# Pairing the score groups of two attentions in a software-pipelined decoder, with new instruction orders on every engine

## What was changed

The lists of all five engines are put in another order, and the tables of bank users follow. On TensorE `sa_scores(1, 1)` is followed by `ca_scores(0, -1)`, and `sa_scores(0, 2)` by `ca_scores(1, -1)`. Before, `ca_scores(1, -1)` and `sa_scores(0, 2)` stood alone and `sa_scores(1, 2)` was followed by `ca_scores(0, 0)`. Several groups work on another item of the pipeline than before. The copies out of PSUM are shared out anew: `ca_output_copy(1)`, `sa_output_copy(1)` and `value_copy(0)` go from ScalarE to VectorE, `query_copy(0)` and `ca_output_copy(0)` from VectorE to ScalarE, which leaves ScalarE eight such copies of 512 columns an item (nine before) and VectorE four (three before). The functions that do the work are unchanged; the copies of the keys and the masks have the keys permuted in both kernels. In the diff the line `if live(n, k):` that stands ahead of each call is left out.

```diff
 pj = banks[6:8]
-s_users = ((0, masked_done[1], 2),
-            (1, masked_done[3], 2))
-cs_users = ((1, cmasked_done[3], -1),
-            (0, cmasked_done[1], 0))
-pv_users = (("sa_outputs0", oT_ready[0], 1),
-            ("sa_outputs1", oT_ready[1], 1))
-cpv_users = (("sa_turn", sa.tnT_ready, 2),
-            ("ca_turn", ca.tnT_ready, 0),
+s_users = ((1, masked_done[3], 1),
+            (0, masked_done[1], 2))
+cs_users = ((0, cmasked_done[1], -1),
+            (1, cmasked_done[3], -1))
+pv_users = (("sa_outputs1", oT_ready[1], 0),
+            ("sa_outputs0", oT_ready[0], 1))
+cpv_users = (("ca_outputs1", coT_ready[1], -3),
+            ("sa_turn", sa.tnT_ready, 2),
             ("ca_outputs0", coT_ready[0], -2),
             ("ff_turn", ff.tnT_ready, -3),
-            ("ca_outputs1", coT_ready[1], -2))
-pj_users = ((("sa_project", sa_out, 0),
+            ("ca_turn", ca.tnT_ready, 0))
+pj_users = ((("value0", v_ready[0], 1),
+            ("sa_project", sa_out, 0),
             ("query0", q_ready[0], 2),
             ("key0", k_ready[0], 2),
-            ("ca_query0", cq_ready[0], 0),
             ("up", hid_ready, -3),
-            ("value0", v_ready[0], 2)),
-            (("ca_project", ca_out, -3),
+            ("ca_query0", cq_ready[0], 0)),
+            (("value1", v_ready[1], 1),
+            ("ca_project", ca_out, -3),
+            ("ca_query1", cq_ready[1], -1),
             ("query1", q_ready[1], 2),
             ("key1", k_ready[1], 2),
-            ("ca_query1", cq_ready[1], 0),
-            ("down", ff_out, -3),
-            ("value1", v_ready[1], 2)))
+            ("down", ff_out, -3)))
 def live(n, k):
...
     for b in range(BLK):
     sp.dma_start(c_pT[i][:, b, :, :], c_blocks[i][32 * b:32 * b + 32, :, :, :]).then_inc(cpT_in[i], 16)
-            next_layer(load_sob, w_sob, 0)
-            next_layer(load_cq, w_cq[0], -1, 0)
-            next_layer(load_cq, w_cq[1], -1, 1)
+            next_layer(load_k, w_k[1], 1, 1)
             next_layer(load_pre, w_pre, -4)
-    ca_move(0, -2)
+            next_layer(load_up, w_up, -4)
+    sa_move(1, 0)
             arrived(w_q[0], 1)
             arrived(w_q[1], 1)
             arrived(w_k[0], 1)
+            next_layer(load_v, w_v[1], 1, 1)
+            next_layer(load_v, w_v[0], 1, 0)
+            next_layer(load_cq, w_cq[0], -1, 0)
+            next_layer(load_cob, w_cob, -3)
+            next_layer(load_b1, w_b1, -4)
+            next_layer(load_b2, w_b2, -4)
+            next_layer(load_down, w_down, -4)
+    ca_move(0, -2)
             arrived(w_k[1], 1)
+            arrived(w_pre, -4)
+            arrived(w_up, -4)
+            next_layer(load_sob, w_sob, 0)
+            next_layer(load_so, w_so, 0)
+            next_layer(load_cq, w_cq[1], -1, 1)
+            next_layer(load_co, w_co, -3)
+    sa_move(0, 1)
+            arrived(w_v[1], 1)
+            arrived(w_v[0], 1)
+            arrived(w_cq[0], -1)
             arrived(w_cob, -3)
+            arrived(w_b1, -4)
             arrived(w_b2, -4)
-            next_layer(load_v, w_v[0], 1, 0)
-            next_layer(load_v, w_v[1], 1, 1)
-            next_layer(load_up, w_up, -4)
-            next_layer(load_b1, w_b1, -4)
-            next_layer(load_down, w_down, -4)
-    sa_move(0, 1)
-            arrived(w_sob, 0)
-            arrived(w_cq[0], -1)
-            arrived(w_cq[1], -1)
-            arrived(w_pre, -4)
-            next_layer(load_so, w_so, 0)
-            next_layer(load_co, w_co, -3)
-    ca_move(1, -2)
-            arrived(w_v[0], 1)
-            arrived(w_v[1], 1)
-            arrived(w_up, -4)
-            arrived(w_b1, -4)
             arrived(w_down, -4)
             next_layer(load_q, w_q[0], 2, 0)
             next_layer(load_q, w_q[1], 2, 1)
             next_layer(load_k, w_k[0], 2, 0)
-            next_layer(load_k, w_k[1], 2, 1)
-            next_layer(load_cob, w_cob, -2)
-            next_layer(load_b2, w_b2, -3)
-    sa_move(1, 1)
+    ca_move(1, -2)
+            arrived(w_sob, 0)
             arrived(w_so, 0)
+            arrived(w_cq[1], -1)
             arrived(w_co, -3)
         def ints(lo, hi):
...
         def body(n, at):
             need, held = counted(pe, at)
-            moved = moves(pe, n, (-2, 1))
+            moved = moves(pe, n, (-3, -2, 0, 1))
             def free(users, name):
...
     last = halves(pj[1][:, 0:E], hid[:, c, :], w2[:, c, :], start=(c == 0), stop=(c == NF - 1))
     last.then_inc(down_done, 1)
+    ca_outputs(1, -3)
+    value(1, 1)
+    value(0, 1)
-    sa_project(0)
+    sa_outputs(1, 0)
+    sa_scores(1, 1)
+    ca_scores(0, -1)
     sa_turn(2)
     ca_project(-3)
-    query(0, 2)
+    sa_project(0)
-    ca_scores(1, -1)
-    ca_turn(0)
-    query(1, 2)
-    key(0, 2)
+    ca_query(1, -1)
     ca_outputs(0, -2)
-    key(1, 2)
+    query(0, 2)
-    sa_scores(0, 2)
+    query(1, 2)
     ff_turn(-3)
+    key(0, 2)
+    key(1, 2)
-    ca_query(0, 0)
-    sa_outputs(0, 1)
-    ca_query(1, 0)
+    ca_turn(0)
     feed_up(-3)
-    sa_scores(1, 2)
-    ca_scores(0, 0)
+    sa_scores(0, 2)
+    ca_scores(1, -1)
+    sa_outputs(0, 1)
     feed_down(-3)
-    value(0, 2)
-    sa_outputs(1, 1)
-    value(1, 2)
-    ca_outputs(1, -2)
+    ca_query(0, 0)
         run(pe, body)
...
             def sa_affine(k):
-    need(v_done[1], k - 1)
+    need(v_done[0], k - 1)
     affine(sa, k, cpv_b, norm_g, norm_b)
             def ca_affine(k):
...
     last = nc.scalar.activation(hid[:, c, :], pj[0][:, c * S:(c + 1) * S], ACT.Relu, bias=b1[:, c:c + 1])
     last.then_inc(hid_ready, 1)
-    ca_output_copy(1, -3)
-    sa_exps(3, 1)
+    sa_output_copy(0, 0)
+    ca_exps(2, -2)
+    ca_query_copy(0, -1)
+    ca_exps(3, -2)
+    sa_exps(0, 1)
+    value_copy(1, 1)
+    sa_exps(1, 1)
     sa_affine(2)
+    sa_exps(2, 1)
+    sa_exps(3, 1)
+    ca_query_copy(1, -1)
+    ca_output_copy(0, -2)
+    query_copy(0, 2)
+    query_copy(1, 2)
+    ff_affine(-3)
     ca_exps(0, -1)
+    key_copy(1, 2)
     ca_exps(1, -1)
     ca_affine(0)
-    query_copy(1, 2)
-    ca_exps(2, -1)
-    ca_exps(3, -1)
-    key_copy(1, 2)
-    ff_affine(-3)
-    ca_query_copy(0, 0)
-    sa_exps(0, 2)
-    ca_query_copy(1, 0)
-    sa_exps(1, 2)
-    sa_output_copy(0, 1)
-    sa_exps(2, 2)
-    value_copy(0, 2)
-    sa_output_copy(1, 1)
-    value_copy(1, 2)
         run(act, body)
...
     held(masked_done[NG - 1], k - 1)
     nc.gpsimd.tensor_copy(sa_mask_now[:, :], rows_of(n + k, sa_mask)).then_inc(sa_mask_set, 1)
-    sa_norm(0, 1)
-    sa_norm(1, 1)
+    ca_norm(1, -2)
+    ca_bias(-3)
     sa_centre(2)
+    ca_norm(2, -2)
     ca_norm(3, -2)
+    set_vals(-2)
+    set_ca_mask(-1)
+    sa_bias(0)
+    sa_norm(0, 1)
+    sa_norm(1, 1)
+    ff_centre(-3)
+    sa_norm(2, 1)
     ca_centre(0)
+    sa_norm(3, 1)
+    set_keys(0)
+    ff_bias(-3)
     set_sa_mask(2)
-    set_vals(-2)
-    ca_bias(-2)
-    sa_norm(2, 1)
-    ff_centre(-3)
-    sa_norm(3, 1)
     ca_norm(0, -1)
-    ff_bias(-3)
-    set_ca_mask(0)
-    set_keys(0)
-    ca_norm(1, -1)
-    ca_norm(2, -1)
-    sa_bias(1)
         run(pool, body)
...
         def body(n, at):
             need, held = counted(dve, at)
-            moved = moves(dve, n, (-3, -2, 0))
+            moved = moves(dve, n, (-3, 0))
             def copy(out, in_, scale=1.0):
     if scale == 1.0:
...
             def ff_add(k):
     add_out(ff, k, down_done, pj[1], ff_out)
+    sa_masks(1, 1)
     sa_stats(2)
+    ca_blocks(0, -2)
+    ca_over(1, -2)
+    ca_output_copy(1, -3)
+    sa_output_copy(1, 0)
+    sa_masks(2, 1)
+    value_copy(0, 1)
+    sa_over(0, 1)
     sa_masks(3, 1)
+    ca_add(-3)
+    ff_stats(-3)
+    sa_add(0)
     sa_blocks(0, 1)
+    sa_over(1, 1)
+    ca_stats(0)
+    ca_masks(0, -1)
+    ca_blocks(1, -2)
+    key_copy(0, 2)
     ca_masks(1, -1)
-    sa_add(0)
-    ca_stats(0)
-    ca_blocks(1, -2)
-    sa_over(1, 1)
+    sa_blocks(1, 1)
-    ca_add(-3)
-    query_copy(0, 2)
-    ff_stats(-3)
+    relu_up(-3)
+    ca_over(0, -1)
     ca_masks(2, -1)
     ca_masks(3, -1)
-    key_copy(0, 2)
-    ca_over(0, -1)
-    ca_output_copy(0, -2)
-    sa_blocks(1, 1)
     sa_masks(0, 2)
-    ca_over(1, -1)
-    sa_masks(1, 2)
-    ca_blocks(0, -1)
-    relu_up(-3)
-    sa_masks(2, 2)
-    ca_masks(0, 0)
-    sa_over(0, 2)
     ff_add(-3)
```

More of the change, by code:

```diff
@@ L1003, in ca_move @@
                             sp.dma_start(c_pT[i][:, b, :, :], c_blocks[i][32 * b:32 * b + 32, :, :, :]).then_inc(cpT_in[i], 16)
-                    next_layer(load_sob, w_sob, 0)
-                    next_layer(load_cq, w_cq[0], -1, 0)
-                    next_layer(load_cq, w_cq[1], -1, 1)
+                    next_layer(load_k, w_k[1], 1, 1)
                     next_layer(load_pre, w_pre, -4)
-                    if live(n, -2):
-                        ca_move(0, -2)
+                    next_layer(load_up, w_up, -4)
+                    if live(n, 0):
+                        sa_move(1, 0)
                     arrived(w_q[0], 1)
@@ L1013, in body @@
```

(200 more changed lines are left out.)

## The computation

```python
# x: 16 x 128 x 128, ctx_512: 16 x 120 x 64; H = 16 heads of D = 64; FF = 512
def _mha(s, t, kv_w, q_w, o_w, o_b, mask):
    k, v = jnp.split(s @ kv_w, 2, axis=-1)
    q = t @ q_w
    k, v, q = (_heads(k), _heads(v), _heads(q))
    scores = jnp.einsum('bhqd,bhkd->bhqk', q, k) * D ** (-0.5)
    scores = jnp.where(mask[:, None] == 0, jnp.float32(-1000000000.0), scores)
    attn = jax.nn.softmax(scores, axis=-1)
    o = jnp.einsum('bhqk,bhkd->bhqd', attn, v)
    o = o.transpose(0, 2, 1, 3).reshape(t.shape[0], t.shape[1], H * D)
    return o @ o_w + o_b

def step(t, p):                      # once for each of the 6 layers
    tn = _ln(t, norm_g, norm_b)
    t = _mha(tn, tn, skv, sq, sow, sob, tgt_mask) + t       # "sa", 128 keys
    tn = _ln(t, norm_g, norm_b)
    t = _mha(src, tn, ckv, cq, cow, cob, src_mask) + t      # "ca", 120 keys
    tn = _ln(t, pg, pb)
    return t + (jax.nn.relu(tn @ w1 + b1) @ w2 + b2), None
```

## Where the time went without the edit

| | |
|---|---|
| time, median of 3 runs | 2220.55 us (2218.3 to 2224.34) |
| the profiled execution | 2226.77 us, span 2225.0 us |
| TensorE (PE) busy over the span | 2151.6 us, 97% |
| VectorE (DVE) | 1749.3 us, 79% |
| ScalarE (ACT) | 1830.3 us, 82% |
| GpSimd (POOL) | 1418.0 us, 64% |
| stretch 400 to 1900 us: PE / DVE / ACT / POOL busy of 1500 | 1500.00 / 1250.86 / 1332.45 / 1034.22 us |
| one item: start of the wq group at 1108.57 to the next at 1129.50 | 20.93 us |
| sa turn (4 matmuls), start 1127.54, next group's start 1127.76 | 0.22 us |
| granted clock in 400 to 1900 us | 1.00 |

### One profiled run, no edit

How to read it: one execution, slowest core, us unless ns; L and a number is a source line. 1 busy time by engine, 2 the same in 40 slices (tenths; PEclk the granted TensorE clock), 3 DMA queues, 4 the chain that set the end, 5 groups by cost and what they waited for, 6 DMA issues and landing times. The chain is left out here.

```text
span 2225.0 us, 96025 instructions
## 1 busy us (share of the span) xinstructions
PE 2151.6 (97%) x31024; PEld 1815.6 (82%) x31024; DVE 1749.3 (79%) x8634; ACT 1830.3 (82%) x7449; POOL 1418.0 (64%) x2634
## 2 busy tenths in 40 slices
PE   7869999999999999999999999999999999999977
PEld 5657888888888888888888888888888888888856
DVE  3548888888888888888888888888888888888854
ACT  2249888888888888888888888888888888888842
POOL 1236766766766666667667667667667667667641
PEclk9989999999999999999999999999999999999988
DMA  7534444545444545444545444544444554444430
GB/s 170 123 87 100 102 97 106 127 115 128 100 94 105 131 114 125 102 96 103 129 118 122 101 100 99 130 122 119 101 103 95 131 124 116 103 105 94 102 80 20
DMA packets 279576, 241.29 MB, mean 108 GB/s; under 512 B 45052, under 2 KB 271460, under 8 KB 279524
## 3 DMA queue, kind: packets, MB, share of 16 engines
q1 hardware_dynamic: 279444, 240.18, 45.7%
q10 hardware_dynamic: 80, 0.49, 0.1%
HBM read 31.89 MB, written 1.05 MB: 15 GB/s over the span
## 5 line engine op out<-in xcount | busy, mean ns | idle before, releaser
L1459 POOL TENSOR_TENSOR L_probs<-L_probs,L_part 128x512 f32<-128x512 f32 x384 | 395.1, 1040 | 426.8 <-DVE L_part L1585 426.6
L1336 ACT ACTIVATE L_probs<-L_masked,L_least 128x128 f32<-128x128 f32 x1536 | 594.3, 390 | 16.3 <-DVE L_least L1566 3.0
L1336 ACT ACTIVATE L_c_probs<-L_c_masked,L_c_least 128x120 f32<-128x120 f32 x1536 | 582.3, 385 | 1.2 <-DVE L_c_least L1566 1.1
L1459 POOL TENSOR_TENSOR L_c_probs<-L_c_probs,L_c_part 128x480 f32<-128x480 f32 x384 | 377.2, 993 | 3.0 <-DVE L_c_part L1585 2.7
L1566 DVE CUSTOM_DVE_ANT_0 L_masked<-bank,L_sa_mask_now 128x128 f32<-128x128 f32 x1536 | 350.0, 284 | 36.3 <-issue 13.9
L1566 DVE CUSTOM_DVE_ANT_0 L_c_masked<-bank,L_ca_mask_now 128x120 f32<-128x120 f32 x1536 | 331.6, 276 | 6.2 <-PE bank L1145 0.9
L1336 ACT ACTIVATION_READ_ACCUMULATOR L_c_probs<-L_c_masked,L_c_least 128x1 f32 x1536 | 292.7, 191 | 0.0
L1336 ACT ACTIVATION_READ_ACCUMULATOR L_probs<-L_masked,L_least 128x1 f32 x1536 | 291.4, 190 | 0.0
L1598 DVE STREAM_TRANSPOSE L_blocks<-L_probs 128x1024 f32<-128x1024 f32 x192 | 238.6, 1243 | 9.1 <-POOL L_probs L1459 6.2
L1598 DVE STREAM_TRANSPOSE L_c_blocks<-L_c_probs 128x1024 f32<-128x1024 f32 x192 | 238.6, 1243 | 3.5 <-POOL L_c_probs L1459 2.0
L1145 PE MATMUL bank<-L_kT,L_qT 64*128 64x128 f32 x3072 | 223.1, 285 | 3.0 <-DVE L_least L1566 3.0
(11 more groups left out here) (164 smaller groups left out, 4351.8 us busy)
## 6 DMA issues: line engine op xcount, KB each, us to landing
L_pT<-L_blocks SPq DMA_DIRECT2D x768, 128.0 KB, 2.7
L_c_pT<-L_c_blocks SPq DMA_DIRECT2D x768, 128.0 KB, 2.7
comb_q<-in_caqT SPq DMA_DIRECT2D x6, 512.0 KB, 4.0
comb_o<-in_L_xattn_ca_ow SPq DMA_DIRECT2D x6, 512.0 KB, 5.7
L_cq<-L_cq_all SPq DMA_DIRECT2D x12, 256.0 KB, 2.8
L_sa_wo<-in_L_xattn_sa_ow SPq DMA_DIRECT2D x6, 512.0 KB, 4.2
L_co<-L_co_all SPq DMA_DIRECT2D x6, 512.0 KB, 3.3
L_w<-in_L_xattn_ff_w SPq DMA_DIRECT2D x12, 256.0 KB, 3.0
```

The source lines that it names most:

```text
L1336: last = nc.scalar.activation(probs[g // 2][:, g % 2 * GH + j, :, 0:w], masked[g % 2][:, j, :].rearrange("q (b c) -> q b c", b=BLK), ACT.E ...
L1459: nc.gpsimd.tensor_tensor(these, these, over, ALU.mult).then_inc(ready[g], 1)
```

## Timing with the edit

Faster: a run takes 0.63% less time than it did.

| | before | after |
|---|---|---|
| time, median of 6 runs each | 2225.2 us | 2209.86 us |
| ratio of the times | | 0.9937, 95% interval 0.9922 to 0.9951 |
| profiled execution, span | 2225.0 us | 2208.4 us |
| PE / DVE / ACT / POOL busy | 2151.6 / 1749.3 / 1830.3 / 1418.0 us | 2127.5 / 1753.1 / 1754.7 / 1431.5 us |
| one item in the steady stretch | 20.93 us | 20.72 us (median) |

The kernel is 0.63% faster, 14 to 15 us. The forecast was a gain of 28.5 us (2220.5 to 2192), twice as much; 2209.86 lies inside its range. The timeline of PE after the change answers to the earlier trace rows: start, duration, line, operation.

The account below looks back on a forecast made before the run. The prediction took the matrix engine to bound the kernel, never idle in the steady stretch at 20.93 us an item. From 2220.5 us it took 34 for fewer visits and added 5 for bank gaps: 2192 us, range 2182 to 2213.

Parts of the forecast that it names:

- each move to the score matmuls with 64 rows and back: On the matrix engine, three visits an item become two; one visit fewer saves 0.35 us an item, 34 us over 96 items.
- the two in the middle: Score groups sa_scores and ca_scores: two lone visits take 2.16 us, the pair 1.97, so pairing saves 0.19 us.
- what is given back: Loss set against the gain, for shorter gaps between users of a PSUM bank: 0.05 us an item, 5 us.
- thin gaps between two users of a PSUM bank: Between key0 and feed_up, likewise query0 and key0: 1.09 us holds a 0.69 us vector copy, leaving about 0.1.
- The strongest other side: Thin gaps and fuller vector engine make the matrix engine wait over 0.4 us an item: 2230 us; chance of slower 0.06.
- a fuller vector engine: One 512-wide copy moves from scalar to vector engine, 18.1 of 20.6 us busy, off the path while its order fits.
- its 34 us: Gain on the matrix engine from one visit fewer to the score matmuls: 0.35 us an item over 96 items.

## Looking back

### Why the prediction was right in its mechanism and too large in its sum

**Main cause of the gain: right, and of the right size.** The forecast said that TensorE bounds the kernel and that each move to the score matmuls with 64 rows and back costs 0.35 us, so three visits an item made into two would save that. The price was confirmed apart from the new orders: when one pair of score groups was separated again by four short matmuls, on TensorE alone, the four groups concerned took 0.350 us more, and the kernel went from 0.9937 to 1.0073 of the time before. The new share of the copies and the new orders of the other engines, kept in that run, do not by themselves make the kernel faster than before. The 0.35 us are 0.100 on the group ahead, 0.10 on the first score group, 0.10 on the last and 0.051 on the group behind; the forecast had 0.11, 0.19 for the two in the middle, and 0.05. The Trainium skill, TensorEngine Tiling (Array Packing), section Key Properties, says that a change of tiling mode drains TensorE. The traces agree in so far as time is lost on both sides of each change; whether it is a drain that takes it, no run here shows.

**The step that failed: what is given back.** The item fell from 20.93 to 20.72 us, 0.21 and not 0.30. The forecast took off 0.05 us an item, 5 us in all, for thin gaps between two users of a PSUM bank, and put everything else at nothing. The key and query groups with those gaps ran at the plain 0.873 us in the changed kernel, so the gaps that it named cost nothing. What was given back was 0.140 us an item and 3.8 us at the layer edges, 16 us in all, and nearly all of it came from two places that the forecast did not look at:

- The edge of TensorE's hardware loop, 0.12 us an item, about 11 us over the steady items. The new order puts the end of the loop body behind 16 matmuls of 128 columns; the old one had matmuls of 512 columns there. The sequencer of TensorE is busy with the branch and the registers for about 1 us, and 0.87 us of queued work does not cover it. With the edge moved behind long matmuls and everything else kept, the item took 20.596 us, within 0.02 of the 20.58 that the visit's price alone gives, and the time fell from 0.9937 to 0.9891 of before. The old kernel with its edge moved among short matmuls lost 0.08 us an item and took 1.0051. The record of the compare-and-branch is 207 ns, and the register work behind it makes up most of the turn. The Trainium skill, Advanced Engine Details and Errata, section Control Flow Timing, gives about 108 ns for a compare-and-branch. That is half of what the trace has here, and the trace decides.
- The layer edges, 3.8 us in all. Weight loads now go out ahead of a move of the probabilities that TensorE needs soon, and are in flight beside it: its last piece took 4.4 us from issue to landing, where 2.5 to 3.0 is what such pieces take in a run without the loads, and TensorE stood 1.04 us for it at the longest of the five edges. With the loads left out the 3.8 us fell to 0.6. The kernel before has the same loads and lost nothing at its layer edges, so the cost came in with the new orders, by the place of the loads or by less room for the move. No run separates these two.

The remaining 0.015 us an item, about 1 us in all, stand on the group ahead of one of the visits, and their cause is open.

**The rest of the account.** The stretch from the seventh item to the last gained 15.0 us (89 items x 0.211 = 18.8, less 3.8). The two ends of the profiled executions gained 1.6 us more: the decoder began 4.0 us earlier, its first six items took 6.3 us less, and what follows the start of the last item took 8.8 us more. Together 16.6 us, which is the difference of the spans. The granted clock differs in the same sense at both ends: its mean was 0.90 before and 0.95 after between 80 us and the seventh item, and 0.86 before and 0.83 after behind the start of the last item. How much of the two differences the clock makes is not shown, so part of this 1.6 us can be chance.

**The strongest other side did not come, but it was near.** The forecast feared that thin gaps and a fuller vector engine would make TensorE wait over 0.4 us an item. They did not in the changed kernel, and the vector engine's busy time stayed at 17.5 us an item. But when the ca scores were put 1.1 us later, VectorE's list slipped and TensorE waited for its last add, 0.37 us an item on top of the visit, and the kernel took 2274 us. In the changed kernel that add is done at 1125.60 us and its reader starts at 1126.25: 0.65 us of room.

**The counting.** The forecast multiplied by 96 items, and there are 89 steady periods, which makes its 34 us 31. The first six periods are not steady: 16.9 to 21.0 us before, 11.6 to 20.8 after.

### What to carry to other kernels

Where TensorE's list is full, count its changes between kinds of row tiling and price them from four groups: the one ahead, the first and last inside, the one behind. When a loop is rotated or reordered, look at which matmuls stand last in the body: the queue must hold more work than the turn of the loop takes (about 1.0 us here), so end the body with the long ones, a change that cost nothing and was worth 10 us here. And where one DMA queue carries both latency-bound moves and bulk loads, look at the items at the edges by themselves, since a median hides them.

### What the runs showed of the hardware that was not expected

- The turn of a hardware loop on TensorE took about 1.0 us from the start of the branch (207 ns) to the first weight load of the next body, and the array ran dry by about 0.1 us when 16 matmuls of 128 columns were all that was left to start. The loss did not stand at one place: 0.074 us before the first group of the new body, 0.018 behind it, and 0.030 three groups further on, ahead of the next visit to the scores; all of it went when the edge was moved.
- The price of a visit to the 64-row matmuls, in float32, is spread over both sides, and is the same whether four matmuls or sixteen stand between the visits: 0.350 us in both runs that took a pair apart.
- Moves of the probabilities that were in flight beside weight loads took up to 4.4 us from issue to landing, against 2.5 to 3.0 in the run without the loads.
